# A decoder layer with mixture of experts on one core: routing and shared expert in one stage, experts in two passes

## The chip, the cores and the metric

The kernel runs on one core of one Trainium2 chip. The metric is the device time of one execution in microseconds; the time given for the kernel before is the median of three runs, 3173.97 us, with 3161.24 us as the lowest and 3190.7 us as the highest.

## The reference, cut to what matters

```python
x = x + attention(layernorm(x))          # 16 x 512 tokens, 256 wide, 16 heads, LoRA, ALiBi
x = x + cross_attention(layernorm(x), ctx)
x = x + ffn(layernorm(x))

def swiglu(x, w1, w2, w3):
    return silu(x @ w1) * (x @ w3) @ w2

def ffn(x):                              # 8192 tokens, 8 experts, 2 of them for each token
    scores = softmax(x @ router_w)
    _, sel = top_k(scores + expert_bias, 2)
    top_scores = take_along_axis(scores, sel)
    out = swiglu(x, sw1, sw2, sw3)       # shared expert, all tokens
    for n, k: out[n] += top_scores[n, k] * swiglu(x[n], w1[sel[n, k]], w2[sel[n, k]], w3[sel[n, k]])
    return out
```

The change touches only the last of the three additions. Both attentions stay as they are.

## The kernel before, in words

The function `attention` computes the first two additions for sixteen batches and leaves x in DRAM (`x2`). Nothing in it is touched. `mixture` then does the feed-forward part in three stages, each a block of its own: all engines meet at the end of one before the next begins. A tile is 128 tokens, so there are 64 tiles. Every product is made of float32r operands split in a high and a low part, three matrix products in place of one.

**Stage 1, `route`** (from L1069), runs eight groups of eight tiles. For one group SP loads x (L1199), DVE takes the moments (L1279, L1282), POOL makes the reciprocal deviation (L1220, L1223), DVE normalises (L1289), ACT makes a second copy of the normalised rows (L1249), PE transposes them (L1399) and multiplies with the router (L1405). DVE and ACT then do softmax, bias and top two, PE ranks the tokens within each expert (L1412 to L1417), and DVE gets the row in DRAM where each token goes. POOL sends the rows with sixteen indirect DMAs (L1228), one for each tile and choice, into the DRAM array `regions`, which has one region for each expert. A row carries 256 values, the weight of the choice and the place in the result. POOL works strictly in order, so the reciprocal deviation of the next group stands behind the sixteen DMAs of this group. In each group one expert's weights are loaded and split too, the high part on ACT (L1243, L1244) and the low part on POOL (L1213, L1214). The last step fills the ends of the regions with pad rows (L1234) and makes the table `where` of tiles.

**Stage 2, `swiglu` without x2** (from L1422), runs 136 tiles of `regions`, 128 for the pairs of token and expert and 8 for the pads. `run_pipeline` writes out, for each engine, a fixed order: in slot s it does stage number k for tile s minus the lag of k. SP loads the rows (L1540), PE transposes (L1721) and does the up products (L1694, six of 512 columns), ACT takes tanh (L1614), DVE makes silu from it and multiplies with weight and gate (L1656, L1660), PE transposes again (L1737) and does the down products (six of 256 columns). ACT copies the result (L1625) and POOL sends it with one indirect DMA (L1586) to `shares`, each row to a place of its own. On POOL the order in a slot is: scatter of tile s-4, then the cast of the place column of tile s (L1580).

**Stage 3, `swiglu` with x2**, runs the 64 tiles of x once more through the shared expert: moments on DVE, reciprocal deviation on POOL, normalising on ACT (L1601), the same products, and POOL adds the two shares and x (L1566, L1569). DVE adds the product (L1675) and SP stores the output.

PSUM banks hold two tiles of each intermediate, and eight row buffers let SP load ahead. `Flow.at` gives the semaphore value for a tile.

## Time and profile before

| | |
|---|---|
| median of three runs | 3173.97 us (3161.24 to 3190.7) |
| the profiled execution's own time | 3183.62 us |
| its span from first to last instruction | 3181.8 us |
| stage 1 (route), 2211 to 2596 us | 385 us |
| stage 2 (experts), 2596 to 2981 us | 385 us |
| stage 3 (shared expert), from 2981 us | 201 us |
| busy over the whole span: PE, DVE, ACT, POOL | 73%, 48%, 32%, 21% |

The busy shares are an average over stages that have different limits; the two attentions take the first 2211 us, and the change leaves them alone. The profile gives the granted clock of TensorE next to the busy times; 1.00 is 2.4 GHz and 0.50 is 1.2 GHz. A DMA instruction on POOL counts as busy only while POOL makes it, and its landing comes later. Matmuls overlap, so their starts, not their durations, give PE's pace.

### The profile page before, as it was taken

The page shows a single profiled execution, that of the slowest core. Times are in us where ns is not written, and L with a number is a line of the kernel's source. Part 1 is how long each engine was busy: PE and PEld are TensorE (multiplying, and loading weights), DVE is VectorE, ACT ScalarE, POOL GpSimd, SP SyncE. Part 2 cuts the span into 40 slices and gives each one's busy share as a digit, 9 for nine tenths or more (in the row PEclk, how much of TensorE's full clock was granted, in tenths as well). Part 3 has the DMA queues.
Part 4 walks back from the last instruction along what each step waited for, and adds up shares of the span by engine and source line. Part 5 has one row for each costly group of instructions (what it writes and reads, how often), then busy time and mean ns, then how long its engine had stood idle before and what let it go on. Part 6 is the DMA issues. An engine that isn't in the chain of part 4 may idle for free. (4 is left out here: it accounts for less than half of the span.)

```text
span 3181.8 us, 52714 instructions
## 1 busy us (share of the span) xinstructions
PE 2316.1 (73%) x13996; PEld 1550.0 (49%) x13997; DVE 1523.7 (48%) x4848; ACT 1009.1 (32%) x2211; POOL 676.6 (21%) x954
## 2 busy tenths in 40 slices
PE   3768878888787787887888878875222139999799
PEld 2435545445454454554544545443222138778677
DVE  4444535445355454454544545433332345555587
ACT  0223333333333333333333233331111114444454
POOL 0000101001011010010100101001444544444587
PEclk8658887787878878788777797886555569999899
DMA  5232242222422323224222242101222223333454
GB/s 112 53 39 55 47 68 61 34 54 47 74 54 34 63 65 47 54 34 81 61 34 54 34 84 58 27 15 34 96 88 88 87 90 97 94 98 95 127 179 149
DMA packets 167597, 219.76 MB, mean 69 GB/s; under 512 B 25472, under 2 KB 114608, under 8 KB 167472
## 3 DMA queue, kind: packets, MB, share of 16 engines
q1 hardware_dynamic: 154416, 182.69, 26.6%
q0 software_dynamic: 13056, 35.81, 3.2%
q14 instruction: 97, 0.79, 0.1%
q8 instruction: 28, 0.46, 0.1%
HBM read 130.12 MB, written 87.18 MB: 68 GB/s over the span
## 5 line engine op out<-in xcount | busy, mean ns | idle before, releaser
L606 ACT ACTIVATE probs<-scores_t 128x512 f32<-128x512 f32 (+1 forms) x896 | 438.2, 534 | 1065.1 <-PE scores_t L873 874.4
L708 DVE CUSTOM_DVE_ANT_0 scratch<-scores,row_mask 128x128 f32<-128x128 f32 (+3 forms) x1024 | 471.1, 488 | 470.3 <-PE scores L857 464.4
L857 PE MATMUL scores<-k_stack,q_stack 50*128 50x128 f32 (+3 forms) x1024 | 329.7, 501 | 212.6 <-DVE row_max L708 131.6
L550 POOL TENSOR_SCALAR rstd<-mean_var 128x4 f32<-128x4 f32 x32 | 7.9, 246 | 1849.3 <-DVE mean_var L677 1849.3
L867 PE MATMUL scores_t<-q_stack,k_stack 52*128 52x512 f32 (+3 forms) x1024 | 234.1, 463 | 148.6 <-DMA q_stack<-max_rows 96.8
L857 PEld LDWEIGHTS scores<-k_stack,q_stack 50*128 50x128 f32 x1024 | 162.8, 235 | 330.9 <-DVE row_max L708 208.7
L884 PE MATMUL outs<-probs,v_ones 128*32 128x512 f32 (+3 forms) x2048 | 240.5, 575 | 0.0
L867 PEld LDWEIGHTS scores_t<-q_stack,k_stack 52*128 52x128 f32 x1024 | 113.1, 212 | 256.8 <-issue 149.5
L1399 PE MATMUL r_turned<-f_eye,rows 128*128 128x128 f32 x128 | 29.1, 421 | 214.0 <-DVE rows L1289 214.0
L1586 POOL DMA_INDIRECT shares<-e_y,e_place x136 | 132.8, 977 | 215.9 <-issue 191.0
L1228 POOL DMA_INDIRECT regions<-rows,slot_no x128 | 124.1, 969 | 65.5 <-issue 38.4
L873 PE MATMUL scores_t<-eye_bf,tri_bf 64*128 64x64 bf16 x2048 | 134.8, 211 | 0.0
L1656 DVE SCALAR_TENSOR_TENSOR e_gated<-e_tanh,e_ups 128x256 f32<-128x256 f32 x136 | 57.3, 421 | 154.3 <-ACT e_tanh L1614 154.3
L1399 PEld LDWEIGHTS r_turned<-f_eye,rows 128*128 128x128 f32 x128 | 26.1, 226 | 214.8 <-DVE rows L1289 190.3
L697 DVE TENSOR_TENSOR feat_lo<-work,feat_hi 128x512 fp32r<-128x512 f32 x128 | 86.3, 690 | 91.5 <-ACT feat_hi L599 91.5
L719 DVE RECIPROCAL o_sum<-work 128x16 f32<-128x16 f32 x128 | 32.9, 257 | 178.3 <-PE work L826 170.3
L795 DVE TENSOR_REDUCE xrow_max<-scores 128x8 f32<-128x512 f32 x128 | 86.2, 685 | 52.7 <-PE scores L963 52.1
L599 ACT CAST feat_hi<-work 128x512 fp32r<-128x512 f32 x128 | 72.7, 588 | 117.5 <-PE work L826 117.3
L1694 PE MATMUL e_ups<-up_hi,e_x_lo 128*128 x272 | 108.5, 399 | 0.0
L1694 PE MATMUL e_ups<-up_lo,e_x_hi 128*128 x272 | 108.5, 399 | 0.0
L1694 PE MATMUL e_ups<-up_hi,e_x_hi 128*128 x272 | 108.3, 398 | 0.0
L884 PEld LDWEIGHTS outs<-probs,v_ones 128*32 128x32 f32 x2048 | 59.1, 128 | 82.6 <-issue 75.1
(279 smaller groups left out, 5484.1 us busy)
## 6 DMA issues: line engine op xcount, KB each, us to landing
stack_dram<-qk SPq DMA_DIRECT2D x64, 512.0 KB, 3.3
q_stack<-stack_dram SPq DMA_DIRECT2D x192, 128.0 KB, 6.7
k_stack<-stack_dram SPq DMA_DIRECT2D x192, 128.0 KB, 7.1
e_rows<-regions SPq DMA_DIRECT2D x136, 129.0 KB, 2.1
s_share<-shares SPq DMA_DIRECT2D x128, 128.0 KB, 2.1
x_in<-in_x SPq DMA_DIRECT2D x16, 512.0 KB, 3.5
...
```

Source lines behind the costliest of these rows:

```text
L599: ins = act.copy(dst, src)
L606: act.activation(bank_of(probs, it, exp_done, n)[:, 0:width], bank_of(scores_t, it, exp_done, n)[:, 0:width], ACT.Exp).then_inc(exp_done.s ...
L697: ins = dve.tensor_tensor(dst, src, hi.bitcast(F32), ALU.subtract)
L708: dve.tensor_tensor_reduce(out=scratch[:, s, 0:w], in0=scores[s][:, 0:w], in1=row_mask[:, T - w:T], scale=1.0, scalar=LOWEST, op0=ALU.add, ...
L795: dve.tensor_reduce(xrow_max[:, n // 2, HC * (n % 2):HC * (n % 2 + 1)], bank_of(scores, it, scores_ready)[:].rearrange("p (h m) -> p h m", ...
L857: pe.matmul(bank[:, 0:w], q_stack[base:base + MAX_ROW, pair, t * P:(t + 1) * P], k_stack[base:base + MAX_ROW, pair, 0:w], start=True, stop ...
L867: pe.matmul(bank[:, col:col + w], k_stack[rows, pair, kt * P:(kt + 1) * P], q_stack[rows, pair, kt * P:T], start=True, stop=False)
L873: ins = pe.matmul(bank[:, at:at + HALF_ROWS], tri_bf[rows, part, :], eye_bf[rows, rows], start=False, stop=part == 1)
L884: ins = pe.matmul(outs[0][VW * j:VW * (j + 1), kt * P:T], v_ones[:, kt, h, :], tile[:, col:col + w], start=(k == 0), stop=(kt == 2), tile_ ...
L1228: pool.indirect_dma_start(regions, bass.IndirectOffsetOnAxis(slot_no[g % 2][:, j:j + 1], 0), rows[g % 2][:, j // RQ, j % RQ, :], None).the ...
L1586: pool.indirect_dma_start(shares, bass.IndirectOffsetOnAxis(place[r][:, 0:1], 0), y[r][:], None).then_inc(stored[r], 16)
L1694: ins = pe.matmul(bank_part, w, x, start=j == 0, stop=j == len(todo) - 1)
```

## The change

The three stages become two. `route_and_share` does the routing, and in the same slots the shared expert, with units of four tiles: matmuls of 512 tokens with the weights as the stationary operand in the up product. It normalises on ACT, splits the low weights on DVE, and stores x plus the shared expert's output as `partial` in DRAM. Each token's row goes to `regions` twice as before, but now there are sixteen regions, one for each choice and expert, and a row carries both weights. POOL's statistics of a unit and its indirect DMAs (two for a slot, from slot 22 on) alternate. The pads are sixteen indirect DMAs in place of eight.

`experts` runs 144 tiles in place of 136, 72 for the first choice and then 72 for the second. For each tile POOL gathers the 128 rows of `partial` by an indirect DMA into `base`, DVE multiplies the product with the weight and adds `base`, and POOL sends the sum with an indirect DMA to `partial` in the first pass and to the output in the second. Before the first gather of the second pass, POOL waits for all scatters of the first. The weight is no longer multiplied into the hidden values, and silu comes from ACT in one function in place of tanh and an operation on DVE. The old third stage with its sums on POOL is gone.

```diff
-ROW = D + 2
+ROW = D + 3
-SLOT_TILES = -(-(PAIRS // P + E - 1) // UNROLL) * UNROLL
+PASS_TILES = -(-(TOKENS // P + E - 1) // UNROLL) * UNROLL
...
+def run_passes(engine, stages):
+    def slot(s):
         for lag, stage in stages:
+            u = s - lag
+            if 0 <= u < 2 * PASS_TILES:
+                stage(u, u % UNROLL, u // PASS_TILES)
+    first = max(2 * UNROLL, UNROLL)
+    for s in range(first):
+        slot(s)
+    for k in range(2):
+        begin = first if k == 0 else PASS_TILES + UNROLL
+        with engine.Fori(begin // UNROLL, (k + 1) * PASS_TILES // UNROLL) as i:
+            for s in range(UNROLL):
+                for lag, stage in stages:
+                    stage(UNROLL * i + (s - lag), (s - lag) % UNROLL, k)
+        if k == 0:
+            for s in range(PASS_TILES, PASS_TILES + UNROLL):
+                slot(s)
+    for s in range(2 * PASS_TILES, 2 * PASS_TILES + max(lag for lag, _ in stages)):
+        slot(s)
...
-        route(nc, a, x2_dram, weights, eye, where, regions)
-        swiglu(nc, weights, eye, where=where, regions=regions, shares=shares)
-        swiglu(nc, weights, eye, x2_dram=x2_dram, shares=shares, out=out)
+        route_and_share(nc, a, x2_dram, weights, eye, where, regions, partial)
+        experts(nc, weights, eye, where, regions, partial, out)
...
+UT = 4
+UNITS = TOKENS // (UT * P)
+XB = 6
+RB = 4
+SPLIT_ORDER = [E] + list(range(E))
+LAST = E - 1
+MOMENTS, RSTD, NORM = 3, 4, 5
+TURN = (6, 8)
+LOGITS = 9
+UP, SILU, HIDDEN = 10, (11, 13), (12, 14)
+DOWN, OUTPUT = 16, (18, 20)
+STORE = 20
+TOP, SCORES, CHOICE, RANKS, PLACES, SCATTER = 17, 18, 19, 20, 21, 22
+SLOTS_OF_SHARED = UT * (UNITS - 1) + STORE + 1
+LAST_SLOT = max(SLOTS_OF_SHARED, RQ * (RG - 1) + SCATTER + RQ)
...
         @block.gpsimd
+            for s in range(LAST_SLOT):
+                u = unit_at(s, RSTD)
+                if u is not None:
+                    n = u % 2
+                    pool.wait_ge(moments_done, u + 1)
+                    pool.tensor_scalar(shift[n][:], mean_var[n][:, :, 0], -1.0, None, ALU.mult)
+                    pool.tensor_scalar(rstd[n][:], mean_var[n][:, :, 1], EPS, None, ALU.add)\
+                        .then_inc(pool_step, 1)
+                    pool.wait_ge(pool_step, 2 * u + 1)
+                    pool.tensor_tensor(rstd[n][:], rstd[n][:], power[:], ALU.pow).then_inc(pool_step, 1)
+                    pool.wait_ge(pool_step, 2 * u + 2)
+                    pool.tensor_tensor(shift[n][:], shift[n][:], rstd[n][:], ALU.mult)\
+                        .then_inc(rstd_ready, 1)
+                g, q = divmod(s - SCATTER, RQ)
+                if 0 <= g < RG:
+                    if q == 0:
+                        pool.wait_ge(slots_ready, g + 1)
+                    for k in range(2):
+                        pool.indirect_dma_start(
+                            regions, bass.IndirectOffsetOnAxis(slot_no[g % RB][:, 2 * q + k:2 * q + k + 1], 0),
+                            rows[g % RB][:, q, :], None).then_inc(scattered[g % RB], 16)
...
+            for j in range(RK):
+                pool.indirect_dma_start(regions, bass.IndirectOffsetOnAxis(pad_no[:, j:j + 1], 0),
+                                        rows[0][:, j % E, :], None).then_inc(pads_stored, 16)
...
         @block.scalar
+            for s in range(LAST_SLOT):
+                u = unit_at(s, NORM)
+                if u is not None:
+                    g, n = u // 2, u % 2
+                    act.wait_ge(rstd_ready, u + 1)
+                    if u == 2 * (RB - 1):
+                        act.wait_ge(pad_tiles_stored, 3 * 16)
+                    if g >= RB and u % 2 == 0:
+                        act.wait_ge(scattered[g % RB], 2 * RQ * 16 * (g // RB))
+                    for q in range(UT):
+                        ins = act.activation(rows[g % RB][:, UT * (u % 2) + q, 0:D], x_in[u % XB][:, q, :],
+                                             ACT.Identity, bias=shift[n][:, q:q + 1],
+                                             scale=rstd[n][:, q:q + 1])
+                    ins.then_inc(norm_done, 1)
                 for c in range(NC):
+                    u = unit_at(s, TURN[c])
+                    if u is not None:
+                        act.wait_ge(turned_ready, 2 * u + c + 1)
+                        if u >= 2 or c and u:
+                            act.wait_ge(logits_ready, u - 1 + c)
+                        if u >= 2:
+                            act.wait_ge(ups_ready, 4 * (u - 1))
+                        act.copy(feat[(2 * u + c) % 3][:], turned[:]).then_inc(feat_copied, 1)
+                        act.copy(feat_hi[u % 2][:, c, :], turned[:]).then_inc(hi_done, 1)
+                for c in range(2):
+                    u = unit_at(s, SILU[c])
+                    if u is not None:
+                        act.wait_ge(ups_ready, 4 * u + 2 * c + 1)
+                        if u:
+                            act.wait_ge(hid_lo_done, 2 * (u - 1) + c + 1)
+                        act.activation(hid[c], ups[(4 * u + 2 * c) % 3][:], ACT.Silu).then_inc(silu_done, 1)
+                    u = unit_at(s, HIDDEN[c])
+                    if u is not None:
+                        act.wait_ge(hidden_done, 2 * u + c + 1)
+                        if u >= 2:
+                            act.wait_ge(downs_ready, 2 * (u - 1))
+                        act.copy(hid_hi[u % 2][:, c, :], hid[c]).then_inc(hid_hi_done, 1)
+                g = group_at(s, TOP)
+                if g is not None:
+                    act.wait_ge(logits_read, g + 1)
+                    act.activation(weight[:], logits[:], ACT.Exp).then_inc(weighed, 1)
+                n = split_at(s)
+                if n is not None:
+                    split(n)
+            act.wait_ge(downs_ready, 2 * UNITS)
+            split(NE - 1)
...
         @block.vector
+            def split(n):
+                e = SPLIT_ORDER[n]
+                dve.wait_ge(w_hi_done, n + 1)
+                dve.tensor_tensor(up_lo[:, e], raw_up[:], up_hi[:, e].bitcast(F32), ALU.subtract)
+                dve.tensor_tensor(down_lo[:, e], raw_down[:], down_hi[:, e].bitcast(F32),
+                                  ALU.subtract).then_inc(w_lo_done, 1)
...
+            def lo_part(u, c):
+                dve.wait_ge(hi_done, 2 * u + c + 1)
+                dve.tensor_tensor(feat_lo[u % 2][:, c, :], turned[:], feat_hi[u % 2][:, c, :].bitcast(F32),
+                                  ALU.subtract).then_inc(lo_done, 1)
+            def hidden(u, c):
+                dve.wait_ge(silu_done, 2 * u + c + 1)
+                dve.wait_ge(ups_ready, 4 * u + 2 * c + 2)
+                dve.tensor_tensor(hid[c], hid[c], ups[(4 * u + 2 * c + 1) % 3][:], ALU.mult).then_inc(hidden_done, 1)
+            def hidden_lo(u, c):
+                dve.wait_ge(hid_hi_done, 2 * u + c + 1)
+                dve.tensor_tensor(hid_lo[u % 2][c], hid[c], hid_hi[u % 2][:, c, :].bitcast(F32),
+                                  ALU.subtract).then_inc(hid_lo_done, 1)
+            def output(u, h):
+                dve.wait_ge(downs_ready, 2 * u + h + 1)
+                x = x_in[u % XB][:, 2 * h:2 * h + 2, :].rearrange("p q d -> p (q d)")
+                dve.tensor_tensor(x, downs[h][:], x, ALU.add).then_inc(output_done, 1)
...
+            split(0)
+            for s in range(LAST_SLOT):
+                g = group_at(s, TOP)
+                if g is not None:
+                    top_of(g)
+                for h in range(2):
+                    u = unit_at(s, OUTPUT[h])
+                    if u is not None:
+                        output(u, h)
+                for c in range(NC):
+                    u = unit_at(s, TURN[c])
+                    if u is not None:
+                        lo_part(u, c)
+                u = unit_at(s, MOMENTS)
+                if u is not None:
+                    moments(u)
+                for c in range(2):
+                    u = unit_at(s, HIDDEN[c])
+                    if u is not None:
+                        hidden(u, c)
+                g = group_at(s, SCORES)
+                if g is not None:
+                    scores_of(g)
+                g = group_at(s, CHOICE)
+                if g is not None:
+                    choice_of(g)
+                g = group_at(s, PLACES)
+                if g is not None:
+                    places_of(g)
+                for c in range(2):
+                    u = unit_at(s, HIDDEN[c])
+                    if u is not None:
+                        hidden_lo(u, c)
+                n = split_at(s)
+                if n is not None:
+                    split(n)
+            split(NE - 1)
...
         @block.tensor
+            def up(u, i):
+                if i == 0:
+                    if u == 0:
+                        pe.wait_ge(w_lo_done, 1)
+                    pe.wait_ge(lo_done, 2 * u + 2)
+                before = 4 * u + i - 3
+                if before >= 0:
+                    pe.wait_ge(hidden_done if before % 2 else silu_done, before // 2 + 1)
+                m = (0, 2, 1, 3)[i] * P
+                n = u % 2
+                todo = [(w, x[n][:, c, :]) for c in range(NC) for w, x in
+                        ((up_hi[:, E, c, m:m + P], feat_hi), (up_lo[:, E, c, m:m + P], feat_hi),
+                         (up_hi[:, E, c, m:m + P], feat_lo))]
+                for j, (w, x) in enumerate(todo):
+                    ins = pe.matmul(ups[(4 * u + i) % 3][:], w, x, start=j == 0, stop=j == len(todo) - 1)
+                ins.then_inc(ups_ready, 1)
...
+            for s in range(LAST_SLOT):
+                    u = unit_at(s, TURN[c])
+                    if u is not None:
+                        turn(u, c)
+                part = part_at(s, DOWN)
+                if part is not None:
+                    down(*part)
+                g = group_at(s, RANKS)
+                if g is not None:
+                    ranks_of(g)
+                part = part_at(s, UP)
+                if part is not None:
+                    up(*part)
+                part = part_at(s, LOGITS)
+                if part is not None:
+                    logits_of(*part)
...
+def experts(nc, weights, eye, where, regions, partial, out):
+        @block.sync
+            with sp.Fori(0, 2 * PASS_TILES // UNROLL) as i:
                 for r in range(UNROLL):
+                    u = UNROLL * i + r
+                    sp.wait_ge(place_ready.sem, place_ready.at(u, 1 - UNROLL))
+                    sp.wait_ge(y_ready.sem, y_ready.at(u, 1 - UNROLL))
+                    row = sp.value_load(where[0:1, 0, bass.ds(u, 1)], min_val=0,
+                                        max_val=PAD_ROWS + (PAD_TILES - 1) * P)
+                    sp.dma_start(rows[r][:], regions[bass.ds(row, P), :]).then_inc(loaded[r], 16)
...
         @block.gpsimd
+            def read_place(u, r, k):
+                pool.wait_ge(loaded[r], times(u, r))
+                wait_stored(pool, u, r)
+                pool.sem_inc(pool_pause, 1)
+                pool.tensor_copy(place[r][:], rows[r][:, D + 2:D + 3]).then_inc(place_ready.sem, 1)
+            def gather(u, r, k):
+                if isinstance(u, int) and u == PASS_TILES:
+                    for n in range(UNROLL):
+                        pool.wait_ge(stored[n], 16 * (PASS_TILES // UNROLL))
+                pool.wait_ge(place_ready.sem, place_ready.at(u, 1))
+                pool.sem_inc(pool_pause, 1)
+                pool.indirect_dma_start(base[r][:], None, partial,
+                                        bass.IndirectOffsetOnAxis(place[r][:, 0:1], 0)).then_inc(based[r], 16)
+            def scatter(u, r, k):
+                pool.wait_ge(y_ready.sem, y_ready.at(u, 1))
+                pool.sem_inc(pool_pause, 1)
+                if k == 0:
+                    pool.indirect_dma_start(partial, bass.IndirectOffsetOnAxis(place[r][:, 0:1], 0),
+                                            base[r][:], None).then_inc(stored[r], 16)
+                else:
+                    pool.indirect_dma_start(out_rows, bass.IndirectOffsetOnAxis(place[r][:, 0:1], 0),
+                                            base[r][:], None, bounds_check=TOKENS - 1, oob_is_err=False)\
+                        .then_inc(stored[r], 16)
+            run_passes(pool, ((4, scatter), (3, gather), (1, read_place)))
...
         @block.scalar
-                act.activation(tanh[s][:], ups[s][:, 0:HID], ACT.Tanh, scale=0.5).then_inc(tanh_done.sem, 1)
+                act.activation(silu[s][:], ups[s][:, 0:HID], ACT.Silu).then_inc(silu_done.sem, 1)
...
+            run_passes(act, ((3, hidden_part), (0, x_part), (1, silu_part)))
...
         @block.vector
+                dve.wait_ge(silu_done.sem, silu_done.at(u, 1))
+                dve.tensor_tensor(hidden[s][:], silu[s][:], ups[s][:, HID:2 * HID], ALU.mult)\
                     .then_inc(ups_free.sem, 1)
...
+                dve.wait_ge(based[r], times(u, r))
+                dve.scalar_tensor_tensor(out=base[r][:], in0=downs[r % 2][:, 0:D],
+                                         scalar=rows[r][:, D + k:D + k + 1], in1=base[r][:],
+                                         op0=ALU.mult, op1=ALU.add).then_inc(y_ready.sem, 1)
+            run_passes(dve, ((3, hidden_part), (0, x_part), (4, output), (1, gate)))
...
+            run_passes(pe, ((1, load_expert), (4, load_expert_again), (3, turn_hidden), (0, turn_x),
+                            (4, down), (1, up)))
```

## Rows read from the trace of the kernel before

**Rows 1.** The page: span of the profiled execution

```profile
span 3181.8 us, 52714 instructions
```

**Rows 2.** Windows of three stages: length, busy PE to POOL, clock, DMA

```profile
2211.00:2596.00 385.00, 77.02 (x512) 72.58 (x512) 121.46 (x575) 47.57 (x66) 179.31 (x171) 0.52 0.27 91
2596.00:2981.00 385.00, 362.58 (x2176) 300.82 (x2176) 213.44 (x544) 182.18 (x544) 159.61 (x272) 0.98 0.31 93
2981.00:3181.00 200.00, 179.87 (x1024) 143.55 (x1024) 151.69 (x448) 96.56 (x256) 158.89 (x321) 0.97 0.56 168
```

**Rows 3.** Timeline, experts stage: start us, us, engine, line, operation

```profile
2965.91 0.98 POOL L1586 DMA_INDIRECT shares<-e_y,e_place  x1 [1.36 <-issue]
...
2967.27 0.38 ACT L1625 COPY e_y<-e_downs 128x256 f32<-128x256 f32 x1 [0.29 <-PE e_downs L1694]
...
2968.45 0.98 POOL L1586 DMA_INDIRECT shares<-e_y,e_place  x1 [1.36 <-issue]
```

**Rows 4.** Tile of the source line L1586: issue to landing

```profile
DMA to landing us min/median/max: 2.4/2.4/4.1
```

**Rows 5.** DMA issues: engine, count, KB each, median us to landing

```profile
e_rows<-regions SPq DMA_DIRECT2D x136, 129.0 KB, 2.1
...
out<-s_y SPq DMA_DIRECT2D x64, 128.0 KB, 1.7
...
regions<-rows,slot_no POOLq DMA_INDIRECT x128, 2.7
```

**Rows 6.** Timeline, POOL alone, from the route stage on

```profile
2385.57 0.97 POOL L1228 DMA_INDIRECT regions<-rows,slot_no  x1 [0.30 <-issue]
...
2431.04 0.97 POOL L1228 DMA_INDIRECT regions<-rows,slot_no  x1 [0.30 <-issue]
...
2588.71 0.96 POOL L1234 DMA_INDIRECT regions<-rows,pad_no  x1 [0.30 <-issue]
...
2610.15 0.98 POOL L1586 DMA_INDIRECT shares<-e_y,e_place  x1 [7.78 <-ACT e_y L1625]
```

**Rows 7.** Timeline, all engines, first instruction of the experts stage

```profile
2596.04 14.27 SPq L1540 DMA_DIRECT2D e_rows<-regions  x11
```

**Rows 8.** Timeline, PE, first at half clock, then at full clock

```profile
2601.14 0.63 PE L1694 MATMUL e_ups<-up_lo,e_x_hi 128*128 x1
2601.56 0.63 PE L1694 MATMUL e_ups<-up_hi,e_x_hi 128*128 x1
...
2801.21 0.40 PE L1694 MATMUL e_ups<-up_hi,e_x_hi 128*128 x1
2801.44 0.39 PE L1694 MATMUL e_ups<-up_hi,e_x_lo 128*128 x1
...
2802.81 0.28 PE L1694 MATMUL e_downs<-down_hi,e_hid_lo 128*128 x1
2802.93 0.28 PE L1694 MATMUL e_downs<-down_lo,e_hid_hi 128*128 x1
```

**Rows 9.** Timeline, DVE, one group's routing chain and the next moments

```profile
2374.94 0.23 DVE L1298 TENSOR_REDUCE top_logit<-logit_bank 128x8 f32<-128x64 f32 x1 [8.60 <-PE logit_bank L1405]
...
2383.47 2.71 DVE L1279 BATCH_NORM_STATS2 f_stats<-f_x_in 128x6 f32<-128x256 f32 x8
2386.21 0.64 DVE L1282 BATCH_NORM_AGGREGATE f_mean_var<-f_stats 128x2 f32<-128x6 f32 x8
```

**Rows 10.** Groups by line: engine, operation, count, busy us, mean ns

```profile
L697 DVE TENSOR_TENSOR feat_lo<-work,feat_hi 128x512 fp32r<-128x512 f32 x128 | 86.3, 690 | 91.5 <-ACT feat_hi L599 91.5
...
L599 ACT CAST feat_hi<-work 128x512 fp32r<-128x512 f32 x128 | 72.7, 588 | 117.5 <-PE work L826 117.3
...
L1660 DVE SCALAR_TENSOR_TENSOR e_hidden<-e_gated,e_rows,e_ups 128x256 f32<-128x256 f32 x136 | 65.4, 481 | 4.8
...
L1601 ACT ACTIVATE s_x_norm<-s_rows,s_shift,s_rstd 128x256 f32<-128x256 f32 x64 | 38.4, 600 | 97.2 <-POOL s_shift L1557 97.2
...
L553 POOL TENSOR_TENSOR rstd<-rstd,power 128x4 f32<-128x4 f32 x32 | 33.4, 1044 | 2.7
```

713 lines of the change are left out of this document (300 added, 413 removed).

## The prediction

> **What bounds the kernel now.** I read the page first for the span, 3181.8 us [rows 1], and then cut it into stages. The attentions end at 2211 us and stay. Three stages follow [rows 2]: route, 385.0 us with PE busy for 77.0 of them at a granted clock of 0.52; experts, 385.0 us with PE busy for 362.6 at 0.98; the shared expert, the last 200.8 us, with PE at 179.9 and POOL at 158.9. So each has another limit, and I took the limits from the timelines.
>
> Route turns once in 2431.04 - 2385.57 = 45.5 us, eight times 364 [rows 6]. It is a chain through all engines, no engine is full: POOL issues sixteen indirect DMAs at 0.97 + 0.30 = 1.27 us, and only then makes the next group's reciprocal deviation, on which everything else waits. In the experts stage one scatter follows the other after 2968.45 - 2965.91 = 2.54 us [rows 3]. That is PE's pace: at full clock six up products at 0.23 and six down products at 0.12 are 2.1 us, and four transposes fill the rest [rows 8]. POOL idles there for more than half of the time, so its waits cost nothing now.
>
> **Part 1: experts in two passes.** POOL's order in a slot becomes scatter(s-4), gather(s-3), cast of a place (s-1). Read it as one line of instructions: gather(u), a cast, scatter(u), gather(u+1). Scatter(u) waits for `y_ready`, so for DVE's output(u), which waits for gather(u) to land. Nothing is issued between that could hide the landing: the eight buffers of `base` don't help, since gather(u+1) stands behind the waiting scatter(u) on POOL. So a closed loop runs once for each tile, and its terms are:
> - gather from issue to landing. The trace has no gather. An indirect write lands 2.4 us after its issue at least and in the median [rows 4], and 2.7 in route, where they follow each other closely [rows 5]. Queues of SP read the same amount in 2.1 and write it in 1.7 [rows 5], so reading is no quicker. Bounds: 2.1 from the direct read, and 2.8 from 2.4 and the 0.4 between read and write. I take 2.7, the upper end being the nearer case, since it is the same kind of instruction with a read in it.
> - DVE's output, one scalar_tensor_tensor of 128x256 with a per-row scalar, 0.48 as `e_hidden` [rows 9], and 0.07 for the handoff (an estimate).
> - from a producer's end to the scatter: ACT ended `e_y` at 2967.27 + 0.38 = 2967.65 and the indirect DMA began at 2968.45, 0.80 us [rows 3].
> - from the scatter to the next gather 1.27, if the gather needs no handoff of its own [rows 6]; 1.77 if it does, as its own wait and count stand before it (0.97 + 0.80).
>
> Sum 2.7 + 0.55 + 0.80 + 1.27 = 5.3 us in place of 2.54; bounds 4.7 (2.1 landing) and 5.9 (2.8, and 1.77). The other engines are hidden in it: at half clock an up product takes 0.42 [rows 8], a tile by doubling 2 x 2.54 = 5.1 us of PE, still below 5.3. DVE has four operations below 0.5 us, as before, and ACT three in place of four. SP's load of tile u now waits for output(u-8), so it still comes four slots, 21 us, ahead of its use and lands in 2.1 [rows 5]. ACT's saved copy, DVE's saved `e_gated` (0.42) and silu in one function bring nothing, as neither engine ends a wait here.
>
> There are 144 tiles, not 136. The first scatter comes 2610.15 - 2596.04 = 14.1 us after the first load [rows 6, 7]. 143 x 5.3 = 757.9, the wait between the passes about 2 (a landing, less the 1.27 that would pass anyway, and a handoff), the last landing and the end 3.5. Sum 777.5 us against 385 before: **+392.5**.
>
> A rule of the Trainium skill bears on the first term (DMA: Bandwidth & Descriptors, "Anatomy of one DMA — SWDGE (gpsimd) path"): a software-generated DMA costs about 2.0 us plus bytes over 436e3, most of it the wait until the write is confirmed. The 2.4 us row agrees. By it a 128 KB gather would take 2.3 us, the loop 4.9, and the stage 57 us less than my sum, as an estimate from that page.
>
> **Part 2: one stage in place of route and shared expert.** Both old stages go, 385.0 + 200.8 = 585.8 us, with the copy of rows on ACT, the second reading of x and POOL's sums. The new one is counted for a unit of four tiles, which is four slots.
> - DVE: moments 2.71/2 + 0.64/2 = 1.7 [rows 9]; eight operations of 128x512 at 0.69 = 5.5 [rows 10]; twice the wait for ACT's cast between `hidden` and `hidden_lo`, 0.6 + 0.2 each, 1.6; half the routing chain, (2383.47 - 2374.94)/2 = 4.3 [rows 9]; half a weight split, moved from POOL, three times 0.69, 1.0. Sum 14.1, up to 1 less where the chain's small operations no longer meet POOL's splits.
> - POOL: eight indirect DMAs 10.2, pow 1.04 [rows 10] with three small operations and handoffs about 2. Sum 12.2.
> - PE at full clock: 24 x 0.23 + 24 x 0.12 + sixteen transposes and logits at about 0.12 = 10.3, and half the ranks, 10.7. At half clock 21.4.
> - ACT: four normalisations 2.4, six casts or copies 3.5, two silu 1.2, exp and splits 1.0: 8.1 [rows 10]. Loads of a table between silu and exp, which the trace before doesn't show, would have 6 us a unit of ACT's idle time to hide in.
>
> SP has one order for stores, x and weights, with x loaded six units ahead; I cost it at nothing, as its longest wait, for a unit's output, stands seven slots before the x that it then loads is needed. DVE is the longest, and it doesn't run free: ACT's second feature copy waits for the last logits of the unit before, at the end of PE's slot, and PE's `ranks_of` waits for DVE's `choice_of`. Once a group that puts 2.4 us of PE (ranks 0.7, up 1.4, logits 0.3, at full clock) on DVE's path. I take 14.5 a unit. The last group's scatters start in slot 78 (22 + 56). Slot 10, the first up product, comes after the load and split of the shared weights and one unit's chain; I put it at 26 us, 14.1 as for the fill of the experts stage and 12 for the weights, an estimate. Then 17 units to slot 78, 246.5; the sixteen scatters 20.3; sixteen pads 20.3 (DVE's last outputs and the split of the last weights end earlier, and its table of tiles, some 25 small operations of 0.2 to 1.3 us, runs beside the pads; uncovered it would cost about 10); then 2596.04 - 2588.71 = 7.3 to the first load of the next stage [rows 6, 7]. Sum 320 against 585.8: **-266**. Bounds: 285 (13 a unit) and 365 (17 a unit).
>
> **Sum.** 2211 + 320 + 777.5 = 3308.5 us of span, 3310 with the 1.8 us around it, against 3183.6 for the profiled execution, which stood 9.6 above the median of 3173.97. On the median's scale **3300 us**, +4.0%.
>
> **Rivals.**
> (a) Faster: the loop isn't closed, or lands far sooner. If POOL only pays for issuing, a tile costs 2 x 1.27 + 0.2 + 0.2 = 2.9, the stage 434 and the kernel 2957. It decides at (970.8 - 320 - 19.6)/143 = 4.41 us a tile: below that the change gains. For it: POOL is busy only 159.6 of 385 us in this stage [rows 2]. Against it: the order is written out, and 4.41 needs a landing of 1.8 us, which no indirect DMA showed. 6%.
> (b) The gather needs the full handoff too, since POOL waits and counts before it: 5.8 us a tile, 3372. 15%.
> (c) TensorE stays at half clock in the new first stage. In route it was at 0.52 with gaps [rows 2]; then PE's 21.4 us a unit bound it, 17 x 6.9 = 117 us more, 3417. Against it: PE would be full there, and stages with PE at 90% had 0.98. 9%.
> (d) A gather lands in 2.1 to 2.2: 4.7 a tile, 3214; with a first stage at its lower bound 3179, no change. 8%: 4% within 1%, 3% slower, 1% faster.
> The forecast itself has 62%.
>
> The range takes 4.9 to 5.8 a tile and 285 to 365: **3215 to 3405**. One per cent, 32 us, is about what a measurement of this kernel tells from no change. Faster 7%, same 4%, slower 89%.
>
> A second rule of the Trainium skill speaks of ACT (ScalarE: Activation LUTs, "What ACT_TABLE_LOAD costs"): a switch between table sets costs 1.283 us and a drain of 1.38. No row here shows a switch. By that page, if silu and exp lie in different sets, two switches a group add 2.7 us a unit to ACT, still below DVE's 14; a switch ahead of an exp that DVE waits for could put 2.7 us a group on the path, 21 us in all, as an estimate from the page.
>
> **What would show it.** In the experts stage: scatters 5.3 us apart; POOL's waits going to DVE's output and DVE's to the gather; PE idle for half, its clock below 0.98. If the distance is near 3, (a) holds, if 5.8 with 0.8 before the gather, (b). In the first stage: 320 us long, DVE the busiest, 14.5 us from moments to moments; a clock near 0.5 with PE full would show (c). The prediction is wrong if the stages' lengths miss 777 and 320 by more than 60.

## The result and the profile after

The changed kernel takes **3379.12 us** (median of 4 runs, 3365.86 to 3404.08); the kernel before takes 3178.7 beside it (4 runs, 3161.24 to 3190.7). The ratio is **1.064, 95% interval 1.056 to 1.073**: slower, as forecast at 3300 with a range of 3215 to 3405. The profiled execution took 3365.86 us with a span of 3364.0, 13.3 below its median. The profiled one of before had stood above its median, so I compare spans and stages. Of all executions used below only the profiled one of e10_all counts as slow, being 1.8% above the fastest of its kernel: its ratio and median leave it out, and its stage lengths are not compared.

The busy times of the page, which answer to those of before:

```profile
PE 2404.6 (71%) x13868; PEld 1607.7 (48%) x13869; DVE 1434.5 (43%) x4515; ACT 974.5 (29%) x2012; POOL 675.5 (20%) x833
...
PE   3778878877878887777787787747764666666664
...
DVE  4444544535535545545445444236662222222222
```

The last ten slices are the experts stage. PE falls to 6 tenths there, DVE to 2; no engine is full. The same in stretches: the first stage, pass 1 and pass 2 of the experts (columns as in [rows 2]):

```profile
2210.00:2557.00 347.00, 207.85 (x1280) 181.92 (x1280) 185.03 (x658) 137.73 (x234) 182.02 (x212) 0.81 0.41 135
2557.00:2960.00 403.00, 262.37 (x1212) 207.12 (x1212) 110.02 (x298) 82.10 (x231) 158.05 (x220) 0.85 0.24 74
2960.00:3364.00 404.00, 236.26 (x1092) 186.50 (x1092) 102.94 (x278) 71.90 (x203) 156.71 (x212) 0.84 0.21 65
```

Against [rows 2]: route and shared expert, 585.8 us together, became 347.3 us (2210.3 to 2557.6). TensorE works there for 208 us, and its granted clock is 0.81, not route's 0.52. The experts stage went from 385 to 806.4 us (2557.6 to 3364.0). So -238.5 and +421.4, less 0.7 since the first stage starts at 2210.3 and not at the 2211 of [rows 2], make the +182.2 us of span.

The loop that the prediction described, on POOL and on DVE, in pass 1 (start, duration, what ran, idle time before it and its releaser):

```profile
2900.68 0.99 POOL L1757 DMA_INDIRECT partial<-e_base,e_place  x1 [2.82 <-DVE e_base L1818]
2901.98 0.99 POOL L1750 DMA_INDIRECT e_base<-partial,e_place  x1 [0.30 <-issue]
...
2906.04 0.99 POOL L1757 DMA_INDIRECT partial<-e_base,e_place  x1 [2.87 <-DVE e_base L1818]
```

```profile
2904.76 0.48 DVE L1818 SCALAR_TENSOR_TENSOR e_base<-e_downs,e_rows,e_base 128x256 f32<-128x256 f32 x1 [3.88 <-DMA e_base<-partial,e_place]
```

Read it as a circle. The scatter is issued at 2900.68, the next gather 1.30 later (0.99 of its own and 0.30 idle). DVE's output starts 2.78 after the gather was issued, takes 0.48 and ends at 2905.24. The scatter begins 0.80 later, at 2906.04. Sum 1.30 + 2.78 + 0.48 + 0.80 = 5.36 us, the distance from scatter to scatter. POOL names DVE as its releaser, DVE names the gather. What the trace says of the gather, all 144 of them together:

```profile
L1750 POOL DMA_INDIRECT e_base<-partial,e_place x144: 977/988/1012, 2562.1 to 3349.7; - x144
...
who waited for it (us, times):
  DVE e_base L1818: 573.4, 143
...
DMA to landing us min/median/max: 2.6/2.8/3.7
```

DVE spent 573.4 us of this stage waiting for it, before 143 of 144 tiles. On the chain that ended last, the landing of the gather is the largest piece that has a name, 12% of the whole span:

```profile
DMA e_base<-partial,e_place 12%; DVE e_base L1818 2%; POOL out L1761 1%; POOL partial L1757 1%; PE e_ups L1833 0%; POOLq L1748 0%; POOLq L1716 0%; DMA partial<-e_base,e_place 0%; POOLq L1740 0%; POOLq L1749 0%; POOLq L1755 0%; DMA e_rows<-regions 0%; POOLq L1761 0%; POOLq L1045 0%; SPq L1728 0%
```

### The profile page after: what moved, and what is told of

Its sections match the earlier page's. It is cut to its first block and busy times, and to the rows that moved or that the text cites. A ratio compares the mean times of both kernels' runs of the same rounds, so it can differ in the third digit from the quotient of the medians.

```text
span 3364.0 us, 50298 instructions
## 1 busy us (share of the span) xinstructions
PE 2404.6 (71%) x13868; PEld 1607.7 (48%) x13869; DVE 1434.5 (43%) x4515; ACT 974.5 (29%) x2012; POOL 675.5 (20%) x833
## 5 line engine op out<-in xcount | busy, mean ns | idle before, releaser
L1818 DVE SCALAR_TENSOR_TENSOR e_base<-e_downs,e_rows,e_base 128x256 f32<-128x256 f32 x144 | 69.6, 483 | 573.4 <-DMA e_base<-partial,e_place 573.4
L1872 PE MATMUL e_turned<-f_eye,e_hidden 128*128 128x128 f32 x288 | 71.9, 337 | 281.4 <-DVE e_hidden L1806 281.4
L1872 PEld LDWEIGHTS e_turned<-f_eye,e_hidden 128*128 128x128 f32 x288 | 32.3, 155 | 345.3 <-DVE e_hidden L1806 308.4
L1750 POOL DMA_INDIRECT e_base<-partial,e_place x144 | 142.5, 989 | 46.5 <-issue 43.3
L1781 ACT ACTIVATE e_silu<-e_ups 128x256 f32<-128x256 f32 x144 | 55.3, 384 | 320.8 <-PE e_ups L1833 320.8
L1786 ACT CAST e_hid_hi<-e_turned 128x256 fp32r<-128x256 f32 x144 | 53.7, 373 | 299.0 <-PE e_turned L1872 299.0
L1833 PE MATMUL e_ups<-up_hi,e_x_hi 128*128 x288 | 134.8, 468 | 0.0
L1833 PE MATMUL e_ups<-up_hi,e_x_lo 128*128 x288 | 131.4, 456 | 0.0
L1833 PE MATMUL e_downs<-down_hi,e_hid_hi 128*128 x288 | 112.9, 392 | 3.6 <-DVE e_hid_lo L1812 3.6
L1761 POOL DMA_INDIRECT out<-e_base,e_place x72 | 71.9, 998 | 216.6 <-DVE e_base L1818 211.2
```

Source lines behind the costliest of these rows:

```text
L1750: pool.indirect_dma_start(base[r][:], None, partial, bass.IndirectOffsetOnAxis(place[r][:, 0:1], 0)).then_inc(based[r], 16)
L1761: pool.indirect_dma_start(out_rows, bass.IndirectOffsetOnAxis(place[r][:, 0:1], 0), base[r][:], None, bounds_check=TOKENS - 1, oob_is_err= ...
L1818: dve.scalar_tensor_tensor(out=base[r][:], in0=downs[r % 2][:, 0:D], scalar=rows[r][:, D + k:D + k + 1], in1=base[r][:], op0=ALU.mult, op1 ...
L1833: ins = pe.matmul(bank_part, w, x, start=j == 0, stop=j == len(todo) - 1)
L1872: ins = pe.transpose(turned[s][:, c * P:(c + 1) * P], hidden[s][:, c * P:(c + 1) * P], eye[:])
```

## The experiments

The theory: POOL is one queue, each gather stands behind the scatter of the tile before, and that scatter waits for the output that waits for its own gather; the landing, 2.8 us, is paid once a tile. The rival: indirect DMAs or their mixture of reads and writes are slow in themselves, or the eight added tiles and the second pass are, whatever the order. Stage lengths in the table are those of the profiled execution; "tile" is the mean distance of two scatters in pass 1 and in pass 2. The "turn" is the slot between the passes.

| kernel | median us | ratio to before [95%] | first stage | experts | tile |
|---|---|---|---|---|---|
| changed | 3379.1 | 1.064 [1.056, 1.073] | 347.3 | 806.4 | 5.42 / 5.51 |
| e1_gather_first | 3001.5 | 0.942 [0.934, 0.950] | 350.0 | 429.8 | 2.78 / 2.83 |
| e2_no_gather | 2988.6 | 0.937 [0.930, 0.943] | 346.0 | 406.3 | 2.71 / 2.70 |
| e3_four_feat | 3364.2 | 1.052 [1.045, 1.060] | 324.6 | 811.0 | 5.44 / 5.53 |
| e4_tanh | 3384.7 | 1.058 [1.051, 1.066] | 346.6 | 808.0 | 5.44 / 5.51 |
| e7_two_gathers | 3569.3 (one run) | | 349.2 | 1000.4 | 6.77 / 6.88 |
| e8_both | 2994.8 | 0.941 [0.935, 0.946] | 324.4 | 432.1 | 2.79 / 2.85 |
| e10_all | 2993.6 (three runs) | 0.938 [0.933, 0.944] | (335.9) | (431.5) | (2.80 / 2.84) |
| e11_cast_on_dve | 2982.9 | 0.935 [0.932, 0.938] | 326.5 | 428.9 | 2.78 / 2.82 |
| e13_two_ahead | 2985.4 | 0.933 [0.928, 0.938] | 323.6 | 415.2 | 2.71 / 2.70 |
| e12_second_to_partial | 3380.2 (one run) | | 346.4 | 800.8 | 5.44 / 5.39 |

e5_silu_alone is an edit of the kernel before and has another set of stages, given with it.

**e1_gather_first.** The two stages of POOL's slot change places, so that the gather of a tile is issued ahead of the scatter of the tile before. Only in the slot where the second pass starts does the scatter still come first, since that gather reads what it wrote.

```diff
-def run_passes(engine, stages):
+def run_passes(engine, stages, at_turn=None, turn=-1):
...
-        for lag, stage in stages:
+        for lag, stage in at_turn if s == turn else stages:
...
-            run_passes(pool, ((4, scatter), (3, gather), (1, read_place)))
+            run_passes(pool, ((3, gather), (4, scatter), (1, read_place)),
+                       at_turn=((4, scatter), (3, gather), (1, read_place)), turn=PASS_TILES + 3)
```

> Only the order on POOL is changed: in each slot the gather of the next tile is issued ahead of the scatter of the tile before, except once at the turn between the passes. Theory of the closed loop: the landing of gather(u+1) now runs under scatter(u), so what is left is the larger of PE's 2.54 us and POOL's own line, two indirect DMAs at 1.27, a cast of 0.2 and a handoff, 2.8 to 3.2 us a tile. The experts stage falls from 806 us to 415 to 475, the kernel to about 2980 to 3060, below the kernel before. Rival of the transfers (gathers and scatters in flight together slow each other, or the landing is what costs wherever it stands): 4 us a tile or more, stage above 590, kernel above 3150. Rival of PE's clock (the tile is long because PE works in gaps at a lower clock): less than 50 us gained.

The experts stage went from 806.4 to 429.8 us, the kernel from 1.064 to 0.942 of the one before. Nothing else was touched: the number of DMAs and their bytes are the same, and so are the semaphores that each waits for. POOL's timeline in pass 2:

```profile
2799.16 0.99 POOL L1750 DMA_INDIRECT e_base<-partial,e_place  x1 [0.15 <-issue]
2800.45 1.02 POOL L1761 DMA_INDIRECT out<-e_base,e_place  x1 [0.30 <-issue]
2801.45 0.23 POOL L1741 CAST e_place<-e_rows 128x1 uint32<-128x1 f32 x1
2801.83 0.99 POOL L1750 DMA_INDIRECT e_base<-partial,e_place  x1 [0.15 <-issue]
2803.38 1.02 POOL L1761 DMA_INDIRECT out<-e_base,e_place  x1 [0.55 <-issue]
```

A gather, a scatter and a cast follow one another after 0.15 to 0.55 us each, where POOL used to stand idle for almost 3 us ahead of each scatter. Two indirect DMAs a tile cost POOL 2.7 us, hardly more than the 2.54 that a tile took before [rows 3]. The stage's clock is 0.97 again, with PE busy for nine tenths of it:

```profile
2565.00:2994.00 429.00, 386.58 (x2304) 320.97 (x2304) 216.97 (x576) 140.51 (x433) 315.47 (x432) 0.97 0.43 131
```

DVE still waits for the gather, 1.35 us in the mean where it was 4.0; the waits of 2700 to 2900 us (total, times, longest):

```profile
DVE e_base L1819 <- DMA e_base<-partial,e_place: 86.5, 64, 6.5
```

So what made the kernel slower was the place of one instruction in POOL's order. The rival that the DMAs are slow in themselves falls. The circle is not gone, though: gather(u) is followed by scatter(u-1), gather(u+1), scatter(u) and only then gather(u+2), so that the same waits are now shared by two tiles. In pass 1 the medians are 2.80 us from a gather to the start of its output, 0.48 for the output, 0.82 to the scatter and 1.35 to the next gather. That is 5.45 for two tiles, and two tiles took 5.46 in the median.

**e2_no_gather.** No gather at all; DVE adds to a part of the loaded rows in its place.

```diff
-            run_passes(pool, ((4, scatter), (3, gather), (1, read_place)))
+            run_passes(pool, ((4, scatter), (1, read_place)))
...
-                dve.wait_ge(based[r], times(u, r))
+                dve.wait_ge(place_ready.sem, place_ready.at(u, 1))
...
-                                         scalar=rows[r][:, D + k:D + k + 1], in1=base[r][:],
+                                         scalar=rows[r][:, D + k:D + k + 1], in1=rows[r][:, 0:D],
```

> The gather of partial rows is left out; DVE adds the tile's normalised rows in their place with the same operation, so the output lacks the earlier partial sums. Theory of the closed loop: with no landing to wait for, a tile costs what PE costs, 2.54 to 2.6 us, and the experts stage takes 144 x 2.57 + 20 = 390 us; the eight tiles more than before show as 20 us. Rival (wait for DVE's output and the scatter alone make the loop long, the gather is a part of it only): 3.5 us or more a tile, a stage above 520.

406.3 us where I expected 390, and 2.55 us from scatter to scatter in the median (2.71 in the mean), which is the pace of [rows 3]:

```profile
2801.05 0.98 POOL L1761 DMA_INDIRECT out<-e_base,e_place  x1 [1.54 <-DVE e_base L1818]
...
2803.58 0.98 POOL L1761 DMA_INDIRECT out<-e_base,e_place  x1 [1.35 <-DVE e_base L1818]
```

This prices the parts of the experts stage. The eight added tiles cost 8 x 2.71 = 22 us, about the whole excess of 406.3 over 385. A gather in the better order adds 429.8 - 406.3 = 23.5 us; in the changed kernel's order it adds 400.

**e7_two_gathers.** A second gather of the same rows into an extra buffer, ahead of the first one, and DVE waits for both.

```diff
+                pool.indirect_dma_start(again[r][:], None, partial,
+                                        bass.IndirectOffsetOnAxis(place[r][:, 0:1], 0)).then_inc(based2[r], 16)
                 pool.indirect_dma_start(base[r][:], None, partial,
...
+                dve.wait_ge(based2[r], times(u, r))
                 dve.wait_ge(based[r], times(u, r))
```

> The changed kernel with its suspected cost doubled: POOL gathers the same rows twice, first into a buffer that nothing reads, and DVE waits for both. Theory of the closed loop: the second gather stands on POOL's line for 1.27 to 1.3 us and its landing follows its issue, so a tile goes from 5.4 to 6.7 us and the experts stage from 806 to about 990. Rival (the loop's length is the transfers' own time, which two gathers double): 7.5 us or more a tile. Rival (the gathers overlap whole, since only landings count): under 6 us.

```profile
2802.31 1.02 POOL L1761 DMA_INDIRECT partial<-e_base,e_place  x1 [2.89 <-DVE e_base L1823]
2803.64 0.96 POOL L1752 DMA_INDIRECT e_again<-partial,e_place  x1 [0.31 <-issue]
2804.91 0.95 POOL L1754 DMA_INDIRECT e_base<-partial,e_place  x1 [0.30 <-issue]
...
2809.07 1.02 POOL L1761 DMA_INDIRECT partial<-e_base,e_place  x1 [3.01 <-DVE e_base L1823]
```

The tile grew from 5.42 to 6.77 us in the mean of pass 1: by little more than one issue (0.96 + 0.31 = 1.27), not by a second landing. This confirms the circle from the other side. The landing of the added gather runs behind what POOL issues meanwhile, and only what is issued ahead of the gather that is waited for lengthens it.

**e3_four_feat.** The wait that the first stage spends most on is DVE's for ACT's cast of a feature block, and ACT itself waits at the copy before it (line 1347):

```profile
DVE f_feat_lo L1410 <- ACT f_feat_hi L1348: 65.6, 27, 4.2
ACT f_feat L1347 <- issue: 64.4, 13, 7.8
```

That copy may only overwrite one of three feature buffers when the unit before is through its logits. A fourth buffer moves the wait one unit back. To make room for it x is loaded five units ahead in place of six.

```diff
-XB = 6
+XB = 5
...
-        feat = [sb(f"f_feat{n}", [P, UT * P]) for n in range(3)]
+        feat = [sb(f"f_feat{n}", [P, UT * P]) for n in range(4)]
...
-                        if u >= 2 or c and u:
-                            act.wait_ge(logits_ready, u - 1 + c)
+                        if u >= 2:
+                            act.wait_ge(logits_ready, u - 1)
...
-                        act.copy(feat[(2 * u + c) % 3][:], turned[:]).then_inc(feat_copied, 1)
+                        act.copy(feat[(2 * u + c) % 4][:], turned[:]).then_inc(feat_copied, 1)
```

> A fourth feature buffer in the first stage (with five x buffers in place of six to make room), so that ACT's second feature copy no longer waits for the last logits of the unit before. Theory that this wait is what takes a unit from 14.5 to 16 us: DVE's and ACT's waits on that copy (65.6 and 64.4 us in 220 us) shrink to a third, the first stage goes from 347 to 320 to 330 us. Rival (DVE's work and the table loads set the unit, another wait comes last in its place): 340 us or more. The experts stage keeps its 806 us.

```profile
DVE f_feat_lo L1410 <- ACT f_feat_hi L1348: 37.0, 14, 3.2
...
ACT f_feat L1347 <- PE r_turned L1573: 15.8, 12, 2.6
```

The stage went from 347.3 to 324.6 us. ACT's 64.4 us ahead of the copy became 15.8, and DVE's wait 37.0 in place of 65.6. So 22.7 of the 27.3 us by which the first stage missed its forecast are this one wait. DVE's wait did not shrink to a third, as I had expected, but to a little over half. On the total it is at the edge of what the runs tell (3364.2 against 3379.1, intervals that overlap); the stage length and e8_both, where it comes back, carry it.

**e4_tanh.** Tanh in place of Silu in the first stage, so that ACT never changes its table there.

```diff
-                        act.activation(hid[c], ups[(4 * u + 2 * c) % 3][:], ACT.Silu).then_inc(silu_done, 1)
+                        act.activation(hid[c], ups[(4 * u + 2 * c) % 3][:], ACT.Tanh).then_inc(silu_done, 1)
```

> Tanh in place of Silu in the first stage alone, so that its hidden values are others and exp and this function can share a table. Theory that the sixteen table loads of 1.28 us lie on the path of the first stage: it gets 15 to 21 us shorter, 347 to about 328. Rival (ACT has room for them, only the exp that DVE waits for is delayed): at most 10 us, and if ACT is hidden altogether less than 4. The experts stage keeps its 806 us.

The changed kernel loads a table sixteen times there, twice a group:

```profile
L1355 ACT ACT_TABLE_LOAD x8 | 10.3, 1283 | 0.1
L1365 ACT ACT_TABLE_LOAD x8 | 10.3, 1283 | 0.1
```

With Tanh no such row is left, 20.6 us of ACT less, and the stage is 346.6 in place of 347.3 us. The loads lie in ACT's idle time; they cost nothing.

**e5_silu_alone.** The opposite cut: silu alone, on the kernel before.

```diff
-                    ins = dve.scalar_tensor_tensor(out=picked[:, k], in0=chosen[:, k], scalar=0.5,
+                    ins = dve.scalar_tensor_tensor(out=picked[:, k], in0=chosen[:, k], scalar=1.0,
...
-                act.activation(tanh[s][:], ups[s][:, 0:HID], ACT.Tanh, scale=0.5).then_inc(tanh_done.sem, 1)
+                act.activation(tanh[s][:], ups[s][:, 0:HID], ACT.Silu).then_inc(tanh_done.sem, 1)
...
-                dve.scalar_tensor_tensor(out=gated[s][:], in0=tanh[s][:], scalar=1.0, in1=ups[s][:, 0:HID],
-                                         op0=ALU.add, op1=ALU.mult).then_inc(gated_ready.sem, 1)
-                dve.wait_ge(gated_ready.sem, gated_ready.at(u, 1))
-
-                dve.scalar_tensor_tensor(out=hidden[s][:], in0=gated[s][:],
-                                         scalar=0.5 if shared else rows[r][:, D:D + 1],
+                dve.scalar_tensor_tensor(out=hidden[s][:], in0=tanh[s][:],
+                                         scalar=1.0 if shared else rows[r][:, D:D + 1],
```

> The kernel before with one part of the change alone: silu comes from ACT in one function, and DVE's gated (0.42 us a tile) goes; the routing weight is no longer halved. The step of the prediction costed this at nothing: PE sets the 2.54 us of a tile in the experts stage and POOL the 2.93 in the shared one. Theory: within 8 us of the kernel before, stages of 385, 385 and 201 us. Rival (DVE's order reaches PE through ups_free, which now comes one operation earlier): 0.1 us a tile or more, 15 to 30 us faster.

3174.6 us against 3187.3, ratio 0.996 [0.991, 1.000]. Experts and shared expert in its profile:

```profile
2583.00:2966.00 383.00, 360.97 (x2176) 300.39 (x2176) 160.06 (x408) 183.24 (x545) 159.56 (x272) 0.99 0.32 94
2966.00:3165.00 199.00, 178.78 (x1024) 142.62 (x1024) 126.45 (x384) 96.54 (x256) 158.75 (x321) 0.97 0.56 169
```

DVE is busy for 160 and 126 us there, 53 and 25 less than in [rows 2], and that brings 2.5 and 0.7 us of the stages' lengths; route is 5 longer (391 us against 385). Work taken from an engine that ends no wait bought nothing that can be told from none. So in the kernel before silu alone is worth nothing, and nothing points to it as a part of the +6.4%.

**e8_both** joins e1_gather_first and e3_four_feat; its diff is those two.

> Both edits that helped: the gather ahead of the scatter of the tile before, and the fourth feature buffer with five x buffers. If the stages are independent, as the block boundary between them makes them, the gains add: first stage 325, experts 430, the kernel about 22 us below the one with the order alone, 2965 to 2985 us. Rival (the gain of the feature buffer is lost in the longer scatters or in the attentions' own spread): no difference beyond 10 us between the two.

First stage 324.4, experts 432.1: the two gains add up in the stages, 347.3 + 806.4 - 756.5 = 397.2 us, as they did singly, 22.7 + 376.6 = 399.3. The median did not follow: 2994.8 is only 7 below e1_gather_first where I expected 22, and the ratios, 0.941 and 0.942, can't be told apart. An edit worth 22 us is below the spread of four executions here, 35 to 42 us (see the last section), so the total neither confirms nor denies it.

**e10_all** adds to it that PE does a unit's logits ahead of the up product of the slot.

```diff
-                part = part_at(s, UP)
-                if part is not None:
-                    up(*part)
                 part = part_at(s, LOGITS)
                 if part is not None:
                     logits_of(*part)
+                part = part_at(s, UP)
+                if part is not None:
+                    up(*part)
```

> As the kernel with both edits, and PE does the logits of a slot ahead of its up product. Theory that the rest of the first stage's unit is set by the chain from PE's logits to ACT's copy and DVE: each logits group ends 1.4 us earlier, the unit falls below 14.5 us and the first stage from 325 to 305 to 318. Rival (DVE's 14 us of work are the bound once the copy is free, or PE now stalls for DVE's logits read, 2.2 us a group): 320 to 330 or longer.

The kernel did not gain: 2993.6 against 2994.8, ratios 0.938 and 0.941 with intervals that overlap. So the theory, 305 to 318 us for the first stage, has nothing for it. The one profile is of the execution that is set aside above, and in it PE waits longer at the logits for DVE than in the same stretch of e8_both, 23.7 us in five places against 14.1 in five:

```profile
PE logit_bank L1603 <- DVE logits L1432: 23.7, 5, 5.8
```

```profile
PE logit_bank L1603 <- DVE logits L1432: 14.1, 5, 4.4
```

That is what the rival says, PE stalling for DVE's reading of the logits with the up product now behind that wait. From this one execution it is a reading and not shown.

**e11_cast_on_dve.** Was the 2.78 of e1_gather_first POOL's own line (two issues and a cast), or the landing with one tile of lead? e8_both with the cast of the place on DVE:

```diff
-            def read_place(u, r, k):
-                pool.wait_ge(loaded[r], times(u, r))
...
+            def read_place(u, r, k):
+                dve.wait_ge(loaded[r], times(u, r))
+                wait_stored(dve, u, r)
+                dve.tensor_copy(place[r][:], rows[r][:, D + 2:D + 3]).then_inc(place_ready.sem, 1)
+            run_passes(dve, ((3, hidden_part), (0, x_part), (4, output), (1, gate), (1, read_place)))
```

> As the kernel with both edits (gather first, four feature buffers), and the cast of the place column is moved from POOL to DVE, so that POOL's line for a tile is two indirect DMAs alone. Theory that POOL's line of 0.99 + 0.30 + 1.02 + 0.2 + 0.15 is what keeps a tile at 2.72 to 2.79 us: it falls to PE's 2.55 to 2.6 and the experts stage from 432 to 408 to 415 us, the kernel 2960 to 2985. Rival (the gather issued one tile ahead lands after 2.8 us, so the landing is still the period): 2.7 us or more a tile, 425 us or more.

The tile stays at 2.78 / 2.82 and the stage at 428.9. The theory that POOL's line of instructions set this pace fell. What is left is the circle over two tiles, and without the cast it stands plainly in the rows, POOL's and one of DVE's:

```profile
2703.28 0.96 POOL L1744 DMA_INDIRECT e_base<-partial,e_place  x1 [0.30 <-issue]
2704.55 0.98 POOL L1751 DMA_INDIRECT partial<-e_base,e_place  x1 [0.30 <-issue]
...
2707.34 0.98 POOL L1751 DMA_INDIRECT partial<-e_base,e_place  x1 [0.54 <-issue]
2708.63 0.96 POOL L1744 DMA_INDIRECT e_base<-partial,e_place  x1 [0.30 <-issue]
```

```profile
2706.04 0.48 DVE L1812 SCALAR_TENSOR_TENSOR e_base<-e_downs,e_rows,e_base 128x256 f32<-128x256 f32 x1 [1.29 <-DMA e_base<-partial,e_place]
```

From the gather at 2703.28 to its output 2.76, the output 0.48, to its scatter 0.82, to the gather after the next 1.29: 5.35 us for two tiles, or 2.68 each, more than the 2.57 that two issues take. The scatters come 2.56 and 2.79 apart in turn, as only every second one has to wait for the circle.

**e13_two_ahead.** So the gather gets one tile more of lead: lag 2 in place of 3. The circle is then shared by three tiles, 5.35 / 3 = 1.8 us each by estimate, less than PE and POOL need for a tile. At the turn two gathers follow the last scatter of pass 1.

```diff
-            run_passes(pool, ((3, gather), (4, scatter)), at_turn=((4, scatter), (3, gather)), turn=PASS_TILES + 3)
+            run_passes(pool, ((2, gather_ahead), (4, scatter)), at_turn=((4, scatter), (2, gather_ahead)),
+                       turn=PASS_TILES + 3)
```

Here `gather_ahead` leaves out tile `PASS_TILES` in its own slot and does it one slot later, ahead of the next.

> As the kernel with the cast on DVE, and the gather is issued two tiles ahead of the scatter in place of one; at the turn of the passes it comes after the last scatter as before. Theory of the landing (2.8 us against a tile of 2.6): DVE's waits for the gather vanish, a tile costs 2.55 us in the median and the stage 405 us, as without any gather. If POOL's line was the only bound, no difference to the kernel with the cast on DVE beyond 5 us.

```profile
DVE e_base L1820 <- DMA e_base<-partial,e_place: 6.9, 3, 5.7
```

DVE's wait for the gather, 86.5 us in 64 places in the same stretch of e1_gather_first, is 6.9 in three, 5.7 of it at the turn. The stage takes 415.2 us where I expected 405, nine above the one without gathers. The mean tile is the same as there, 2.71 and 2.70. The nine are at the ends: 8.4 us from the last scatter of pass 1 to the first of pass 2, against 2.6, and 10.2 from the last scatter to the end of the span, against 5.8. In places POOL issues scatter, gather, scatter without a gap, 2.60 us a tile:

```profile
2799.23 1.02 POOL L1755 DMA_INDIRECT out<-e_base,e_place  x1 [0.30 <-DVE e_place L1827]
2800.55 0.97 POOL L1744 DMA_INDIRECT e_base<-partial,e_place  x1 [0.31 <-issue]
2801.83 1.02 POOL L1755 DMA_INDIRECT out<-e_base,e_place  x1 [0.30 <-issue]
```

Ratio **0.933 [0.928, 0.938]**: the best version beside e11_cast_on_dve, from which the total can't tell it, though its stage can. Both medians are some 200 us below those of the kernel before taken beside them. The changed kernel was at 1.064 of its own.

**e12_second_to_partial.** Pass 2's tile is 0.1 us longer than pass 1's. Its scatter differs in two things: it goes to the output, and it is bounds-checked. Here pass 2 scatters as pass 1 does.

```diff
-                if k == 0:
+                if True:
                     pool.indirect_dma_start(partial,
```

> The changed kernel with the second pass scattering to the partial rows too, without bounds, so that the output is not written. It asks why a tile costs 5.51 us in the second pass and 5.40 in the first. If the destination or the bounds of the scatter cost it: 5.40 in both, the experts stage 8 us shorter. If the second pass's own rows or gathers cost it: 5.5 stays.

Pass 2's tile fell from 5.51 to 5.39. The scatters of POOL in pass 2 (count, busy, mean ns), in the changed kernel and then here:

```profile
L1761 POOL DMA_INDIRECT out<-e_base,e_place x67 | 66.9, 998 | 200.9 <-DVE e_base L1818 195.6 <-issue 5.3
```

```profile
L1757 POOL DMA_INDIRECT partial<-e_base,e_place x69 | 68.3, 991 | 201.1 <-DVE e_base L1818 195.7 <-issue 5.3
```

The destination or the form of the scatter carries the 0.1 us, 8 us over the pass (the stage is only 5.6 shorter, as pass 1 took 5.44 a tile in this one execution). The means (998 against 991 ns) explain little of it. The step that grew stands before the scatter. In pass 2 of the changed kernel:

```profile
3352.52 0.48 DVE L1818 SCALAR_TENSOR_TENSOR e_base<-e_downs,e_rows,e_base 128x256 f32<-128x256 f32 x1 [5.04 <-DMA e_base<-partial,e_place]
3353.89 0.99 POOL L1761 DMA_INDIRECT out<-e_base,e_place  x1 [3.24 <-DVE e_base L1818]
```

```profile
L1761 POOLq MOVE  x72: 29/29/38, 2962.2 to 3353.1; - x72
```

From the end of DVE's output to the scatter it is 0.89 us here, where the rows of pass 1 have 0.80; these are the medians of either pass too, and e12 has 0.80 in both. The scatter of pass 2 alone has a MOVE ahead of it on POOL's queue, once a tile. A delay that ends before the DMA begins points to the bounds-checked form and not to the destination, but the two were not changed apart.

## Why the prediction was right, and which terms were off

It was right in sign, mechanism and range. Spans: 2211 + 320 + 777.5 = 3308.5 forecast, 2210.3 + 347.3 + 806.4 = 3364.0 measured, 55.5 more. Medians are 79 apart: the rest is that the profiled execution of before stood 9.6 above its median and that of after 13.3 below.

- **The closed loop** (part 1) is what happened, and e1_gather_first is its proof. Terms, forecast and measured: landing 2.7, 2.78 to the start of DVE's output; output with its handoff 0.55, 0.48 as the handoff is already in the 2.78 (the 0.48 of `e_hidden` stands in [rows 10], not in [rows 9]); DVE to scatter 0.80, 0.80; scatter to gather 1.27, 1.30. Sum 5.3 against 5.36, on the mean 5.42 and 5.51. Over 71 tiles a pass that is +8.3 and +14.6 us, the second for a cause that I did not foresee: 0.09 us more ahead of each scatter of pass 2 (e12_second_to_partial).
- **Ends of the stage.** First scatter after 13.0 us (14.1 forecast), the turn 7.7 (7.3). From the last scatter to the end of the span 10.1 where I took 3.5: mis-sized by 6.6. It is 5.8 in e2_no_gather and 10.1 in e1_gather_first, so 4.3 of it come with the gathers; what they do there stays open.

```profile
2955.24 0.99 POOL L1757 DMA_INDIRECT partial<-e_base,e_place  x1 [3.85 <-DVE e_base L1818]
2958.78 0.98 POOL L1750 DMA_INDIRECT e_base<-partial,e_place  x1 [2.55 <-DMA partial<-e_base,e_place]
...
2962.96 1.01 POOL L1761 DMA_INDIRECT out<-e_base,e_place  x1 [3.00 <-DVE e_base L1818]
```

At the turn the gather waits, 2.55 us, for the landing of the scatter that it reads; it is the only place where it does.
- **The clock and the other engines.** I took it that PE at half clock still hides in 5.3 us. The clock was granted at 0.85 and 0.84, PE busy for 262 of 403 us; nothing waited on PE in the loop.
- **The first stage**: 347.3 for 320, inside my bounds of 285 to 365 but mis-sized by 27.3. The step that was off is **14.5 us a unit**; it took about 16 (13.7 to 17.7). I had named the cause, ACT's second feature copy waiting for the last logits of the unit before, and priced it at 2.4 us once a group; it was paid in nearly every unit, thirteen times 5 us of ACT's wait in 220 us. e3_four_feat took 22.7 us out with it. The block's end was near: 10.1 us from the last pad to the first load of rows where I took 7.3. That DVE's tail is covered by the pads held. Two bounds were not what their terms give: with 13 and 17 us a unit the sum is 295 and 363, not 285 and 365, and both ends of the range taken together are 3208 and 3417, not 3215 and 3405. The measured 3379 lies inside either.
- **The rival rule on the DMA.** The Trainium skill (DMA: Bandwidth & Descriptors, "Anatomy of one DMA — SWDGE (gpsimd) path") gave 2.3 us for the gather and a stage 57 us shorter, as an estimate from that page. The 144 gathers landed in 2.6 us at least and 2.8 in the median; the measurement decides, and the rows of route [rows 5] were the better guide.
- **Table loads.** They exist, sixteen of 1283 ns, as the Trainium skill says for one (ScalarE: Activation LUTs, "What ACT_TABLE_LOAD costs"). The drain that it adds does not show in the trace here: the load starts 0.02 us after the silu's end and the exp 0.01 after the load's. And the 21 us that they could have put on the path are not there (e4_tanh).

```profile
2490.37 0.60 ACT L1355 ACTIVATE f_hid<-r_ups 128x512 f32<-128x512 f32 x1 [0.61 <-PE r_ups L1592]
2490.99 1.28 ACT L1365 ACT_TABLE_LOAD   x1
2492.28 0.26 ACT L1365 ACTIVATE weight<-logits 128x64 f32<-128x64 f32 x1
```

- **Rivals.** (b), a full handoff ahead of the gather, would have shown 0.80 before it; the row shows 0.30. (c) fell: clock 0.81 over the stage, 0.91 in its middle (2260 to 2480 us). (d) fell with a landing of 2.8. (a), the loop not closed, is what e1_gather_first built: I gave 2.9 us a tile and a stage of 434, and the swapped order has 2.78 to 2.83 and 429.8. So the prices on both sides of the 4.41 us at which the sign turns came out, and the written order of two lines decided between them. That 2.9 was so near is in part luck: it is the sum of POOL's line with the cast, and e11_cast_on_dve took the cast out and kept the 2.78, which the circle over two tiles sets.
